# Two normalisations around the attention, per sequence inside its steps, with weight loads moved into earlier programs

## What was changed

`normalize` stays only ahead of the scan. The pair of norms ahead of the attention and the pair behind it become 16 events of one sequence each (8 and 8) inside the attention's steps; the first event runs in steps -8 to -5, the last in steps 72 to 75. The first events write the attention's input into `z` (`y_tok`), the others write `xn_tok`. The attention's weights are issued in `stage0_output`, those of the state-space program at the end of the attention's DMA queue, those of the experts (and the prefill, with the second sequence) one by one behind the transfers of the state-space program. The small preparing blocks are dissolved into the engines' streams; the rotary tables and the mask move from VectorE to GpSimd.

```diff
 def stage1_load(nc, ctx, dram):
-    with nc.Block() as block:
-        @block.sync
-        def _(sp):
-            for dst, name in loads:
-                sp.dma_start(dst[tuple([slice(None)] * len(dst.shape))], dram[name]).then_inc(S.load, 16)
+    def rotary_table(pool, l):
+        pool.tensor_tensor(tab[:, l, :, :, :].rearrange("p j c d -> p j (c d)"), base[:, :, :, :].rearrange("p j c d -> p j (c d)"),
+                           spread(gain[:, l, :, :].rearrange("p c d -> p (c d)"), 1, TILES), ALU.mult).then_inc(S.tab, 1)
+    def prepare(pool, con):
+        pool.wait_ge(S.tables, len(tables) * 16)
+        rotary_table(pool, 0)
+        pool.tensor_copy(mask[:, :, :, :], spread(mask_f[:, :, :], 2, PAIRS)).then_inc(S.prep, 1)
+        pool.tensor_copy(ident16[:, :], con["ident"]).then_inc(S.prep, 1)
...
 def stage1
+        NORMS, EARLY, LATE = 2 * BATCH, -2 * TILES, UNITS + 3 * TILES
+        at_step = lambda e, i: (TILES * (e - 2) if e < BATCH else TILES * (e + 3)) + i
+        norms_at = lambda k, i: [e for e in range(NORMS) if at_step(e, i) == k]
...
             def transpose_z(n):
                 if layer(n):
                     pe.wait_ge(S.b2, n - BATCH + 1)
+                else:
+                    pe.wait_ge(S.nx, n + 1)
...
         @block.scalar
+            def scale_rows(f, dst, src, sem):
+                act.wait_ge(S.noff, f + 1)
+                for j in range(TILES):
+                    last = act.activation(dst[:, j, :], src[:, j, :], ACT.Identity, bias=noff[:, j:j + 1], scale=nrstd[:, j:j + 1])
+                last.then_inc(sem, 1)
-            for k in range(-AHEAD, UNITS + 2 * TILES):
+            for k in range(EARLY, LATE):
...
+                for e in norms_at(k, 1):
+                    scale_rows(2 * e, rows(e), rows(e), S.ny)
+                for e in norms_at(k, 3):
+                    scale_rows(2 * e + 1, of_seq(z if e < BATCH else xn, e), of_seq(x, e), S.nx)
...
         @block.gpsimd
+            def inverse_deviation(f):
+                e, second = divmod(f, 2)
+                pool.wait_ge(S.nveps, f + 1)
+                at_least(pool, (S.nx, S.ny)[second], e + second)
+                step(pool, pool.tensor_tensor(nrstd[:, :], nvar[:, :], con["mhalf"][:, 0:TILES], ALU.pow), S.nrs, f + 1)
+                pool.tensor_tensor(noff[:, :], nmean[:, :], nrstd[:, :], ALU.mult).then_inc(S.noff, 1)
...
                 if is_unit(k + 2):
                     scale_k(k + 2)
+                for e in norms_at(k, 1):
+                    inverse_deviation(2 * e)
+                for e in norms_at(k, 3):
+                    inverse_deviation(2 * e + 1)
+                if k == EARLY + 1:
+                    w["prepare"](pool, con)
+                if k == 0:
+                    w["rotary_table"](pool, 1)
...
         @block.vector
+            def row_statistics(f, src):
+                own_n.start(f)
+                at_least(dve, S.noff, f)
+                for j in range(TILES):
+                    dve.bn_stats(nstats[:, j, :], src[:, j, :]).then_inc(S.nbn, 1)
+                dve.wait_ge(S.nbn, (f + 1) * TILES)
+                for i in range(MOMENTS):
+                    own_n(moment_step(dve, i, nstats, nmean[:, :], ndiff[:, :], nvar[:, :], -1))
+                dve.tensor_scalar(nvar[:, :], nvar[:, :], EPS, None, ALU.add).then_inc(S.nveps, 1)
+                own_n.end()
+
+            def output_statistics(e):
+                if e >= BATCH:
+                    dve.wait_ge(S.b2, e + 1)
+                row_statistics(2 * e, rows(e))
+
+            def add_residual(e):
+                dve.wait_ge(S.ny, e + 1)
+                step(dve, dve.tensor_tensor(of_seq(x, e), of_seq(x, e), rows(e), ALU.add), S.nadd, e + 1)
+                row_statistics(2 * e + 1, of_seq(x, e))
...
                 if j == 3 and is_turn(n - 1):
                     value_chunk(n - 1, 1)
+                for e in norms_at(k, 0):
+                    output_statistics(e)
+                if k == EARLY:
+                    edges()
+                for e in norms_at(k, 2):
+                    add_residual(e)
...
 def stage3_load(nc, ctx, dram):
+    def issue(sp, e):
+        if e == 0:
             sp.dma_start(small[:, :], dram["e_small"]).then_inc(S.small, 16)
             sp.dma_start(pad[:, :], dram["e_pad"]).then_inc(S.pad, 16)
             sp.dma_start(b2[:, :, :], dram["eb2"]).then_inc(S.b2, 16)
-            for e in range(EXPERTS):
-                sp.dma_start(wts[:, e, :], dram["ew"][:, e, :]).then_inc(loaded[e], 16)
+        if e == 1:
             sp.wait_ge(S.pad, 16)
             sp.dma_start(scratch.rearrange("(i p) w -> p i w", p=P), spread(pad[:, :], 1, BLOCKS)).then_inc(S.prefill, 16)
+        sp.dma_start(wts[:, e, :], dram["ew"][:, e, :]).then_inc(loaded[e], 16)
...
 def build(nc, x, consts, w0, out, extra):
+        in_sequences = xn_tok[:, :, :].rearrange("p (b j) d -> p b (j d)", b=BATCH)
+        normalize(nc, con, x_tok, xn_tok)
+        stage0(nc, xn_tok, in_sequences, con, w0)
+        w2 = stage2_load(nc, ctx, extra)
+        with ExitStack() as weights:
+            w1 = stage1_load(nc, weights, extra)
+            stage0_output(nc, in_sequences, con, y_tok, w1["issue"])
+            stage1(nc, y_tok, con, w1, x_tok, xn_tok, w2["issue"])
+        w3 = stage3_load(nc, ctx, extra)
+        stage2(nc, xn_tok, y_tok, con, w2, w3["issue"])
         stage3(nc, con, y_tok, x_tok, w3, out.rearrange("b s d -> (b s) d"))
```

More of the change, by code:

```diff
@@ L116, in moments, with normalize @@
         own(moment_step(dve, i, stats, mean[:, :], diff[:, :], var[:, :]))
-def normalize(nc, tag, con, y, x, xn):
+def normalize(nc, con, x, xn):
     GROUPS = 4
@@ L126, in normalize @@
     with ExitStack() as ctx:
[L127 to L133, removed]
+        sb = lambda n, s: ctx.enter_context(nc.sbuf_tensor(f"n0_{n}", s, F32))
+        S = semaphores(nc, ctx, "n0", "stats own veps rstd offset")
+        stats = sb("stats", [P, NT, 6])
+        mean, diff, var, rstd, offset = (sb(n, [P, NT]) for n in ("mean", "diff", "var", "rstd", "offset"))
         block = ctx.enter_context(nc.Block())
@@ L138, in _, with moment @@
         def _(dve):
[L139 to L146, removed]
+            def moment(g, n):
+                s = g * MOMENTS
                 if n == 0:
-                    dve.wait_ge(stats_of[i], (g + 1) * G)
+                    dve.wait_ge(S.stats, (g + 1) * G)
@@ L149, in moment @@
                 if n > 2:
-                    dve.wait_ge(a, s + (n - 2 if n < 5 else n))
-                m = (mean[:, i, group(g)], diff[:, i, group(g)], var[:, i, group(g)])
+                    dve.wait_ge(S.own, s + (n - 2 if n < 5 else n))
+                m = (mean[:, group(g)], diff[:, group(g)], var[:, group(g)])
                 if n < MOMENTS:
-                    moment_step(dve, n, stats[:, i, group(g), :], *m, -1).then_inc(a, 1)
+                    moment_step(dve, n, stats[:, group(g), :], *m, -1).then_inc(S.own, 1)
@@ L154, in moment @@
                 else:
-                    dve.tensor_scalar(m[2], m[2], EPS, None, ALU.add).then_inc(veps[i], 1)
-            for i, src in parts:
-                for g in range(GROUPS + 1):
+                    dve.tensor_scalar(m[2], m[2], EPS, None, ALU.add).then_inc(S.veps, 1)
+            for g in range(GROUPS + 1):
+                for j in range(G if g < GROUPS else MOMENTS + 1):
                     if g < GROUPS:
[L160 to L176, removed]
+                        dve.bn_stats(stats[:, g * G + j, :], x[:, g * G + j, :]).then_inc(S.stats, 1)
@@ L178, in _ @@
+                    if g > 0 and j <= MOMENTS:
+                        moment(g - 1, j)
+            for g in range(GROUPS):
+                dve.wait_ge(S.rstd, g + 1)
+                for t in range(g * G + ACT_TILES, (g + 1) * G):
+                    dve.tensor_scalar(xn[:, t, :], x[:, t, :], mean[:, t:t + 1], rstd[:, t:t + 1], ALU.add, ALU.mult)
         @block.gpsimd
         def _(pool):
[L180 to L186, removed]
+            for g in range(GROUPS):
+                pool.wait_ge(S.veps, g + 1)
+                step(pool, pool.tensor_tensor(rstd[:, group(g)], var[:, group(g)], con["mhalf"][:, 0:G], ALU.pow), S.rstd, g + 1)
+                pool.tensor_tensor(offset[:, group(g)], mean[:, group(g)], rstd[:, group(g)], ALU.mult).then_inc(S.offset, 1)
@@ L188, in _ @@
         @block.scalar
         def _(act):
[L190 to L199, removed]
+            for g in range(GROUPS):
+                act.wait_ge(S.offset, g + 1)
+                for t in range(g * G, g * G + ACT_TILES):
+                    act.activation(xn[:, t, :], x[:, t, :], ACT.Identity, bias=offset[:, t:t + 1], scale=rstd[:, t:t + 1])
@@ L547, in _, with stage0_output @@
                 sum_state(LAST, n)
-def stage0_output(nc, y, con, y_tok):
+def stage0_output(nc, y, con, y_tok, loads):
     with ExitStack() as ctx:
@@ L555, in stage0_output, with _ @@
```

(147 more changed lines are left out.)

11 lines of the change are left out of this document (4 added, 7 removed).

## What the kernel has to compute

```python
x = x + _layernorm(scan(_layernorm(x)))            # state scan, weights L0_attn
x = x + _layernorm(attention_ffn(_layernorm(x)))   # 2 layers: local attention and gated FFN, weights L0_ffn
x = x + _layernorm(mamba2(_layernorm(x)))          # state-space block, weights L1_attn
x = x + _layernorm(experts(_layernorm(x)))         # top-1 of 8 experts, weights L1_ffn
```

## The kernel as it stood

| | |
|---|---|
| median of 3 runs | 1772.63 us (1764.77 to 1775.11) |
| the profiled execution, its own time | 1760.83 us |
| its span in the trace | 1759.0 us |
| mean granted TensorE clock | 0.871 of full speed |
| busy over the span: TensorE | 1313.6 us (75%) |
| VectorE | 1184.7 us (67%) |
| ScalarE | 982.7 us (56%) |
| GpSimd | 699.7 us (40%) |

### Its profile

One profiled execution on the slowest core, in us unless ns is written; L12 is line 12 of the kernel. 1 busy time (PEld: TensorE's weight loads), 2 busy tenths in 40 slices (PEclk: granted clock), 3 DMA queues, 4 the chain that ended last, 5 costly groups with the idle time before them and its releaser, 6 DMA issues. The chain is left out here.

```text
span 1759.0 us, 30975 instructions
## 1 busy us (share of the span) xinstructions
PE 1313.6 (75%) x9787; PEld 887.7 (50%) x9851; DVE 1184.7 (67%) x3117; ACT 982.7 (56%) x2226; POOL 699.7 (40%) x746
## 2 busy tenths in 40 slices
PE   2377787538899988988899998874079999550984
PEld 1144444215566656566665665662046666340874
DVE  5788888467777767777777687742657878640674
ACT  4755555347676776676767666752425454540552
POOL 1367777533332333333332333310412223346465
PEclk9667767669999999999999999987579999855997
DMA  2000000201111101111111011100700000002320
GB/s 56 0 0 1 1 1 1 99 9 25 26 29 23 29 19 25 27 29 23 29 23 29 19 24 28 29 13 6 224 16 7 4 7 4 4 10 99 86 58 15
DMA packets 44496, 50.81 MB, mean 29 GB/s; under 512 B 21025, under 2 KB 32163, under 8 KB 44210
## 3 DMA queue, kind: packets, MB, share of 16 engines
q1 hardware_dynamic: 41554, 42.48, 9.6%
q0 software_dynamic: 2784, 6.35, 1.1%
HBM read 17.15 MB, written 11.97 MB: 17 GB/s over the span
## 5 line engine op out<-in xcount | busy, mean ns | idle before, releaser
L938 ACT ACTIVATE a_prob<-a_psS,a_nmax,a_rc 128x128 f32<-128x128 f32 x512 | 192.7, 457 | 122.3 <-DVE a_nmax L1095 120.1
L1023 POOL TENSOR_TENSOR a_qr<-a_cq,a_sq_rot 128x512 f32<-128x512 f32 x64 | 81.5, 1273 | 336.8 <-DVE a_sq_rot L1070 336.8
L773 PE MATMUL a_psA<-s_wqkv,a_hT 128*128 128x512 f32 x384 | 187.2, 625 | 18.1 <-issue 16.7
L1093 DVE TENSOR_REDUCE a_mraw<-a_psS 128x4 f32<-128x512 f32 x128 | 87.8, 686 | 101.1 <-PE a_psS L791 99.3
L773 PEld LDWEIGHTS a_psA<-s_wqkv,a_hT 128*128 128x128 f32 x384 | 70.4, 197 | 96.5 <-issue 94.7
L427 POOL TENSOR_TENSOR s_root<-s_ss,con_sb 128x4 f32<-128x4 f32 x104 | 104.7, 1007 | 32.3 <-DVE s_ss L384 28.5
L520 PE MATMUL s_psY<-s_hC,con_sb 128*128 128x320 f32 x208 | 111.8, 647 | 0.0
L1026 POOL TENSOR_TENSOR a_ck<-a_ck,a_sk_rot 128x512 f32<-128x512 f32 x64 | 81.7, 1277 | 74.6 <-DVE a_sk_rot L1070 74.6
L836 PE MATMUL a_psA<-a_v_skew,a_probT 128*64 128x65 f32 x1024 | 85.2, 226 | 30.6 <-issue 25.6
L867 PE MATMUL a_psT<-a_fnT,s_up 128*128 128x512 f32 x192 | 97.9, 634 | 12.5 <-issue 8.4
L474 ACT COPY s_Cs<-s_psC 128x320 f32<-128x320 f32 x104 | 44.3, 426 | 107.0 <-POOL s_hC L434 94.0
(11 more groups left out here) (295 smaller groups left out, 3746.4 us busy)
## 6 DMA issues: line engine op xcount, KB each, us to landing
a_v_skew<-a_v SPq DMA_DIRECT2D x112, 130.0 KB, 2.4
by_expert<-s_pad SPq DMA_DIRECT2D x1, 5050.5 KB, 29.7
e_blk<-by_expert SPq DMA_DIRECT2D x39, 129.5 KB, 2.1
s_wts<-ew SPq DMA_DIRECT2D x8, 515.0 KB, 7.7
a_ft<-y_tok SPq DMA_DIRECT2D x16, 128.0 KB
a_ft<-y_tok SPq DMA_DIRECT2D x16, 127.0 KB
s_wqkv<-wqkv SPq DMA_DIRECT2D x1, 1536.0 KB, 8.4
s_Cs<-s_xc SPq DMA_DIRECT2D x8, 128.0 KB, 2.2
```

The lines of the kernel that those rows point to most:

```text
L773: pe.matmul(psA[:, i, :], h, w["wqkv"][:, layer(n), i, :], start=True, stop=True).then_inc(sem, 1)
L938: last = act.activation(prob[:, r, p, :], psS[:, r, p * P:(p + 1) * P], ACT.Exp, bias=nmax[:, r, p:p + 1], scale=rc[:, k % 4, h:h + 1])
L1023: pool.tensor_tensor(qr[:, :], cq[:, :], sq_rot[:, :], ALU.add).then_inc(S.qr, 1)
L1093: step(dve, dve.tensor_reduce(mraw[:, r, :], psS[:, r, :].rearrange("p (h c) -> p h c", h=PAIRS), AX.X, ALU.max, negate=True), S.mraw, 2 * ...
```

## A guess before measuring

The prediction took TensorE's standstills in the two gaps around the attention to lie on the path that sets the end: 47 us gained, 18 us given back inside the attention, net 29 us, 1743 us, range 1722 to 1762.

## Timing with the edit

New time over old: 0.989, so faster.

The changed kernel took 1749.21 us, median of 4 runs (1741.87 to 1753.92), against 1768.7 us (1763.83 to 1775.11) for the kernel before. The ratio is 0.989, interval 0.9859 to 0.9921: 19.5 us faster by the medians. The profiled execution has a span of 1740.1 us, 18.9 us less than the span before.

The account below looks back on a forecast made before the run.

Parts of the forecast that it names:

- Both gaps lie on the path and would shrink by 23 and 24 us to one sequence's chain.: TensorE's standstills before and behind the attention: 38 to 15 us and 42 to 18 us, gross gain 47 us.
- The chain was put at 11 us: One sequence's normalisation pair ahead of the attention: two norms of 5.1 us and a residual addition of some 0.7.
- The 4 us put on top for block end and memsets: In the first gap, block ends and first memsets were estimated to add 4 us to the 11 us pair.
- Weight loads no longer stand in either gap.: In the gaps before and behind the attention, weight loads would no longer stand; no separate size was given.
- The rest is given back by VectorE: its blocks of 2 to 3 us are late for a product, a quarter exposed, 14 times 1.3 us.: Inside the attention loop, VectorE blocks of 2 to 3 us delay some product; a quarter exposed costs 18 us.
- The same cost for all 14 sequences.: Inside the attention loop, each of the other 14 sequence pairs was charged 1.3 us, 18 us together.
- Net 29 us, 1743 us.: Whole kernel: 47 us gross gain less 18 us given back, ending at 1743 us; chance of faster 0.84.
- The way to the other side: every event exposed whole, 74 us.: Attention loop: VectorE feeds TensorE so closely that 14 pairs cost 74 us against 47, 1800 us; slower had 0.06.
- The prefill could delay a small transfer.: Among the state-space sequences, the moved large prefill could delay a small transfer by a few us more.

Follow-up runs that it names:

- the first pair of traces: One profiled execution each of the kernel before and the changed kernel, neither with an edit: spans 1759.0 and 1740.1 us.
- the other traces without norms in the loop: Kernel before traced again without edit, span 1767.3 us; changed kernel with both normalisations back as blocks of all tiles, early loads kept, span 1753.5 us.
- the two traces of the kernel before: The kernel before, profiled in two single executions without any edit: 1760.83 and 1769.15 us.

## Afterwards

### Why the prediction was right in direction and too large

The main cause of the measured gain: the two standstills of TensorE around the attention shrank from 80.0 to 29.5 us, and the attention became 22 to 24 us longer by the work that moved into it. With the loads moved and the small blocks dissolved, but the norms left as two blocks of all tiles, the kernel took 1748.56 us, ratio 0.9895, against 0.989 for the whole change. So, as far as the intervals tell, the whole gain can be had from the loads and small blocks (18.7 us of the gaps); the norms' move pays back 24.5 of the 31.8 us that it takes out.

- *Both gaps lie on the path and would shrink by 23 and 24 us to one sequence's chain.* Right: by 25.4 and 25.1 us. The chain was put at 11 us; it takes 12.0 ahead of the attention. The 4 us put on top for block end and memsets are shown by no run: beside the chain 0.7 us of the first gap is left.
- *Weight loads no longer stand in either gap.* Right, but they got no price of their own beside the norms. With the loads and small blocks alone the two gaps fell by 18.7 us together, over a third of the whole. The sum did not depend on it, but the reason for the gain did.
- *The rest is given back by VectorE: its blocks of 2 to 3 us are late for a product, a quarter exposed, 14 times 1.3 us.* This is the step that failed: in the turns with a feed-forward part in the engine, and over the whole in the pattern. The total was 22 us in the first pair of traces, and 24 against the other traces without norms in the loop, not 18. In the turns with a feed-forward part an event costs 1.9 us, and 1.5 of that is ScalarE: the second scaling of 1.64 us stands in its program order ahead of the copy of the probabilities, which TensorE waits for. With that scaling issued one step later the turn falls from 52.3 to 50.8 us, and the kernel took 1727.64 us, ratio 0.9805. With VectorE's share of the norm cut by about half (2.3 us less in a turn) the turn stayed at 51.9 us. In the second turn of all, which has no feed-forward part, VectorE's blocks did delay TensorE, by 1.5 and 2.1 us at two projections.
- *The same cost for all 14 sequences.* Wrong: the first two turns, which have no feed-forward part, cost 11.8 us, eight turns 1.9 us each, and the last four pairs run in the attention's tail, where VectorE waited up to 9.4 us for a transfer in the kernel before; from the last input copy to the last b2 addition passed 128.2 and 126.0 us in the two traces of the kernel before, 123.9 and 125.5 in those of the changed one.
- *Net 29 us, 1743 us.* By the first pair of traces the gaps and the attention net 28.4 us, close to the sum, which is luck in part: the gaps gave 3.5 us more than forecast and the attention took 4 us more back. But the medians differ by 19.5 us (14 to 25 by the interval). The first trace of the kernel before has the shortest state-space part of all, 191.0 us; in its second trace it is 199.0, at a lower granted clock, so the 8.6 us that the changed kernel's trace loses there are not shown to be its own. Single executions of one kernel lie up to 14 us apart. Whether a few microseconds of the missing nine belong to the change stays open.
- *The way to the other side: every event exposed whole, 74 us.* It did not come: in a turn with an event VectorE has 4.4 us more to do, and with the scaling out of the way the turn was only 0.4 us longer than without one.
- *The prefill could delay a small transfer.* No run shows it: in both traces of the changed kernel the sequence that holds the prefill took 27.98 us, as one without it at full clock.

What was not isolated: how the 11.8 us of the first two turns divide between VectorE's blocks, ScalarE's scalings and the granted clock, at which TensorE was busy 4.8 us longer there. Cutting VectorE's share left the second turn at 45.0 us of 46.4, and moving the second scaling left it at 46.0, against 39.7 before.

### What to carry to other kernels

When work moves into a software pipeline, its price can be set, as here, by what stands behind it in the same engine's program order and not by the engine's mean share: look up, for each engine, which instruction TensorE waits for next, and put the new work behind that one. Price the parts of a combined change by themselves; here the plain part (loads ahead, small blocks dissolved) earned as much time as the whole, as far as the runs can tell. Idle time that the profile calls "issue" ahead of an instruction with many waits can be another engine's delay; compare the same step in a turn with and without the new work.

### What the runs showed of the hardware

The granted clock of TensorE falls for short stretches inside the state-space part, and in different sequences in the two traces of one kernel. Sequences of the same work took 27.98 us at a mean clock of 1.00, 29.62 at 0.94, 31.04 at 0.89; the kernel before took 191.0 us for its seven intervals in one execution and 199.0 us in another. The second sequence, which has less work, took 26.83 us at 0.99 in the kernel before and 31.81 us at 0.82 in the changed one. The two levels are 1.2 and 2.4 GHz; a mean of 0.89 is a mixture of them. The sequence of 31.04 us ran at the lower level in one stretch. Its window, and TensorE's row shortly ahead of the fall:

```profile
1418.26:1425.09 6.83, 6.83 (x24) 4.47 (x23) 4.23 (x9) 0.65 (x2) 0.72 (x1) 0.50 0.01 2
```

```profile
1415.97 1.05 PE L1310 MATMUL s_psA<-s_win,s_xT 128*128 128x4 f32 x8 [1.18 <-ACT s_xT L1438]
```

TensorE was busy all through the slow stretch, and 2.3 us ahead of it had stood idle for 1.18 us, waiting for the copy of the sequence's input. The Trainium skill (TensorE: Matmul & The Clock Gate, What's actually happening) names full clock as the state of a busy array and half clock as that of an idle one. The trace agrees in so far as idle time stands ahead of the fall. But the same 1.18 us stand in the first trace of the kernel before at the head of a sequence that kept the clock of 1.00 (from 1386.51); what decides which sequences lose the clock is not shown.

In the row of six projections at 419.91 they took 4.51 us at a mean clock of 0.62, where 2.81 us are usual at 1.00.

The 5 MB prefill ran with a DMA share of 0.75 during one sequence's 27.98 us in the changed kernel's first trace without lengthening it.
